# Feed-forward product in fp32 on two row tiles of 64 channels, tokens split by parity

## The chip, the cores and the metric

One Trainium2 chip, one of its cores. The metric is the device time of one execution in microseconds (us); medians are over three runs. The change is judged by the whole time, not by the stage that it touches.

## The reference

Two layers on x of shape (8 images, 64 x 64 tokens, 192 channels), all in fp32. Layer 0 is self-attention over the 4096 tokens of an image with 24 channels per head projection. Layer 1 normalises each token, chooses one of four scan directions per image, and runs a small sequence network along that direction: a product to 384 channels (fc1), a three-tap convolution along the sequence, gelu, and a product back to 192 (fc2).

```python
# layer 0
q, k, v = x @ w_q, x @ w_k, x @ w_v                 # 24 channels each, 4096 tokens
x = gamma * (softmax(q @ k.T) @ v) @ w_o + x
# layer 1
xn = (x - mean) / sqrt(var + eps) * norm_w + norm_b # over 192 channels
dir_idx = argmax(selector(|gradients of xn.mean(-1)|))
seq = scan(xn, dir_idx)                             # rows, columns, or columns backwards
h = seq @ fc1_w.T + fc1_b                           # 192 -> 384
h = depthwise_conv3(h, conv_w) + conv_b             # along the 4096 tokens
x = x + gelu(h) @ fc2_w.T + fc2_b                   # 384 -> 192
```

## The kernel before

Everything of an image stays on the chip. Its 4096 tokens are eight chunks (`NCH`) of `CH` = 512 tokens, a chunk is four tiles (`TC`) of 128. The five engines run programs of their own, written out in order and tied by semaphores; the order of the work is therefore the order of the code in each engine's block. Three stages follow each other per image b:

- **attention(b)**: for each chunk j of queries, `attend` runs over 32 key tiles t, in eight quads. TensorE writes scores (L954) of tile t, ScalarE takes their exponential (L460) into `PE_`, and TensorE sums them with V (`sums_quad`, L918), four key tiles at once on four column tiles of the array. Between them TensorE computes scores in another layout for the maxima of later chunks (L864), which VectorE reduces (L570). Score banks are two (four in the last chunk), so the scores of tile t wait for the exponential of tile t - 2. With each chunk j the rest of chunk j - 1 is done: the sums are copied to `PVS` (L407) and projected (L889), VectorE adds the residual into `X1` and takes statistics, GpSimd makes mean and scale of them, ScalarE normalises four tiles into `XN` behind t = 19, 21, 23 and 25 (L422), TensorE transposes them (`transpose_xn`, L904) and ScalarE copies the result into `XNT` (`copy_xnt`, L412), behind t = 27 and t = 31.
- **turn(b, b + 1)**: the last chunk's output, the choice of direction, and the transposes (L831) and projections (L841) of the next image.
- **feed_forward(b)**: chunk c of the scan. TensorE: `hidden(c)` (L1064) is the fc1 product, for each of `M1` = 3 blocks m of 128 output channels two matmuls over 96 channels each (`XNT` is [96, 2, 4096]), moving 512 tokens into PSUM bank 3 + m. ScalarE copies each block into `HB` with its bias (`hidden_chunk`, L485), makes the middle tap (`middle_tap`, L494) and the gelu (L500) in `T`; VectorE adds the two other taps (L717, L725); TensorE multiplies with W2 (`project_out`, L1100), in two halves. Between these TensorE fits units of scores for the next image (`ahead`, L864), each with its maximum on VectorE. A unit waits until the maximum before it is taken, since they share a bank.

An fp32 product is run by the array in two passes, and the profile counts each pass as a matmul. TensorE's hidden order in the feed-forward is `hidden(2i+2)`, unit, half of `project_out(2i)`, unit, the other half, unit, then the same for 2i+3 and 2i+1. ScalarE's is `middle_tap(2i+1)`, `gelu(2i)`, `hidden_chunk(2i+2)`, then the same for 2i+2, 2i+1 and 2i+3, in a loop of three.

## Time and profile before

| | before |
|---|---|
| median of 3 runs | 2709.18 us (2708.84 to 2715.67) |
| profiled execution, its own time | 2723.49 us |
| its span, first to last instruction | 2720.6 us |
| TensorE busy | 2620.9 us, 96% |
| ScalarE busy | 1951.7 us, 72% |
| VectorE busy | 1879.8 us, 69% |
| GpSimd busy | 405.1 us, 15% |
| mean granted TensorE clock | 0.981 |
| fc1 product (L1064), TensorE busy | 344.7 us in 768 passes |

Busy times are sums over one profiled execution. An engine's share says how full it is on average; what a change is worth depends on which wait ends last in the stage that it touches. Matmuls overlap each other's tails, so the distance of two starts says what a matmul costs, and its own duration does not.

### The profile page before, as it was taken

What the parts mean: (1) busy time and instruction counts of PE and PEld (TensorE: products, weight loads), DVE (VectorE), ACT (ScalarE), POOL (GpSimd) and SP (SyncE); (2) the same over time, 40 slices, a digit from 0 to 9 for tenths busy, and PEclk for the clock granted to TensorE, in tenths of its full rate; (3) what the DMA queues carried; (4) which work ended last, traced back from release to release, by engine and by line L of the source; (5) the groups of instructions that cost most, each with busy time, mean ns of one, the idle gap of its engine ahead of it and who ended that gap; (6) DMA issues with size and microseconds to landing.
All of it is one profiled execution on the core that took longest, in us unless ns stands there. A gap on an engine that the chain in (4) does not pass through costs nothing.

```text
span 2720.6 us, 44533 instructions
## 1 busy us (share of the span) xinstructions
PE 2620.9 (96%) x12668; PEld 1472.3 (54%) x12668; DVE 1879.8 (69%) x2957; ACT 1951.7 (72%) x3323; POOL 405.1 (15%) x1356
## 2 busy tenths in 40 slices
PE   6999999999999999999999999999999999999978
PEld 3455465545755456554565545655466554655536
DVE  4786487865877567784777837787377783787725
ACT  3578766787578875778767777678866778667756
POOL 0012100221012210112001220022200212002220
PEclk9899999999999999999999999999999999999989
DMA  3000301003100121001210012100211002110001
GB/s 102 23 21 22 90 30 41 28 15 90 50 27 22 31 78 46 28 21 30 79 52 22 27 41 66 49 27 20 67 46 44 27 19 80 39 46 20 23 6 47
DMA packets 140931, 111.93 MB, mean 41 GB/s; under 512 B 9547, under 2 KB 135467, under 8 KB 140811
## 3 DMA queue, kind: packets, MB, share of 16 engines
q1 hardware_dynamic: 140810, 110.35, 14.2%
q8 instruction: 73, 1.20, 0.2%
q14 instruction: 48, 0.39, 0.0%
HBM read 51.60 MB, written 25.17 MB: 28 GB/s over the span
## 4 chain that ended last, share of the span: by engine, by line
PE 84%; ACT 8%; issue 3%; DVE 2%; POOL 1%; DMA 1%; SPq 1%; POOLq 0%; ACTq 0%; DVEq 0%; PEldq 0%
PE PS L954 21%; PE PS L918 18%; PE PS L864 17%; PE PS L1100 9%; PE PS L1064 9%; PE PS L889 3%; PE PS L904 3%; PE PS L841 3%; ACT PE_ L460 2%; PE PS L831 2%; ACT T L494 1%; POOL TMP L335 1%; ACT T L500 1%; ACT XN L422 1%; DVE MP L570 1%
## 5 line engine op out<-in xcount | busy, mean ns | idle before, releaser
L570 DVE TENSOR_REDUCE MP<-PS 128x1 f32<-128x1024 f32 (+1 forms) x1024 | 1218.7, 1217 | 368.0 <-PE PS L864 366.9
L460 ACT ACTIVATE PE_<-PS 128x512 f32<-128x512 f32 x2048 | 1108.5, 596 | 358.6 <-PE PS L954 351.1
L954 PE MATMUL PS<-QA,KA 128*128 (+1 forms) x2048 | 737.4, 440 | 22.5 <-ACT PE_ L460 21.8
L864 PE MATMUL PS<-KA,QC 128*128 128x512 f32 (+1 forms) x2048 | 665.9, 430 | 3.0 <-DVE MP L570 2.0
L954 PEld LDWEIGHTS PS<-QA,KA 128*128 128x128 f32 x2048 | 349.9, 190 | 569.1 <-ACT PE_ L460 480.4
L918 PE MATMUL PS<-PE_,V 128*32 128x512 f32 x4096 | 552.6, 612 | 0.0
L864 PEld LDWEIGHTS PS<-KA,QC 128*128 128x128 f32 x2048 | 378.2, 192 | 112.5 <-issue 30.6
L1064 PE MATMUL PS<-XNT,W 96*128 96x512 f32 (+1 forms) x768 | 344.7, 599 | 2.5 <-issue 1.9
L335 POOL TENSOR_TENSOR TMP<-ST 128x4 f32<-128x4 f32 x192 | 35.9, 203 | 1862.8 <-DVE ST L604 1862.8
L1100 PE MATMUL PS<-W,T 128*128 128x192 f32 x1536 | 271.7, 328 | 16.3 <-ACT T L500 12.1
L1100 PEld LDWEIGHTS PS<-W,T 128*128 128x128 f32 x1536 | 251.8, 190 | 40.1 <-ACT T L500 26.2
L1064 PEld LDWEIGHTS PS<-XNT,W 96*128 96x128 f32 x768 | 145.1, 191 | 166.9 <-issue 161.4
L586 DVE RECIPROCAL RS<-PS 128x2 f32<-128x2 f32 x128 | 20.5, 160 | 285.0 <-PE PS L889 285.0
L494 ACT ACTIVATE T<-HB,CB,CW 128x512 f32<-128x512 f32 x192 | 142.5, 804 | 73.9 <-PE PS L1100 72.3
L485 ACT ACTIVATE HB<-PS,FB 128x512 f32<-128x512 f32 x192 | 122.9, 679 | 61.4 <-PE PS L1064 61.4
L918 PEld LDWEIGHTS PS<-PE_,V 128*32 128x32 f32 x4096 | 80.9, 108 | 150.7 <-issue 128.9
L365 POOL TENSOR_TENSOR X<-X,B 128x768 f32 x64 | 116.1, 1815 | 290.0 <-ACT XN L422 290.0
L717 DVE SCALAR_TENSOR_TENSOR T<-HB,CW,T 128x512 f32<-128x512 f32 x192 | 132.5, 745 | 29.8 <-ACT T L494 29.8
L422 ACT ACTIVATE XN<-X,nmr,rstd 128x192 f32 (+1 forms) x256 | 139.2, 550 | 17.2 <-POOL nmr L353 12.9
L335 POOL TENSOR_TENSOR TMP<-TMP,CST 128x4 f32<-128x4 f32 x448 | 136.8, 316 | 15.1
L725 DVE SCALAR_TENSOR_TENSOR T<-HB,CW,T 128x512 f32<-128x512 f32 x192 | 132.9, 747 | 3.6
L841 PE MATMUL PS<-XTC,WQKV 96*96 96x512 f32 x256 | 122.2, 599 | 0.0
(87 smaller groups left out, 1660.0 us busy)
## 6 DMA issues: line engine op xcount, KB each, us to landing
XL<-in_x SPq DMA_DIRECT2D x64, 384.0 KB, 3.7
XR<-in_x SPq DMA_DIRECT2D x64, 384.0 KB, 3.4
out_x<-X SPq DMA_DIRECT2D x64, 384.0 KB, 2.6
QC<-QA SPq DMA_DIRECT2D x208, 64.0 KB, 1.8
QA<-QA SPq DMA_DIRECT2D x64, 128.0 KB, 2.4
KA<-KA SPq DMA_DIRECT2D x64, 128.0 KB, 2.4
QC<-QA SPq DMA_DIRECT2D x8, 384.0 KB, 3.6
W<-in_fc SPq DMA_DIRECT2D x2, 288.0 KB
```

Of the source, the lines that this page charges most:

```text
L335: pool.tensor_tensor(out, x, y, how).then_inc(pool_step, 1)
L422: nc.scalar.activation(XN[:, t, :, 0:HC], X1[:, bass.ds(j * TC + t, 1), :].rearrange("p a (k c) -> p (a k) c", k=2), ACT.Identity, bias=nm ...
L460: nc.scalar.activation(PE_[:, t % PS_SLOTS, :], PS[:, score_bank(j, t), :], ACT.Exp).then_inc(exp_done, 1)
L494: ins = nc.scalar.activation(T[:, s, m, :], HB[:, u, m, 1:CH + 1], ACT.Identity, bias=CB[:, m:m + 1], scale=CW[:, m, 1:2])
L570: nc.vector.tensor_reduce(where, PS[:, bank:bank + 2, :], AX.XY, ALU.max).then_inc(max_done, 1)
L725: ins = nc.vector.scalar_tensor_tensor(T[:, ts, m, :], HB[:, s, m, 2:CH + 2], CW[:, m, 2:3], T[:, ts, m, :], ALU.mult, ALU.add)
L841: ins = nc.tensor.matmul(PS[0:3 * G, 4 + u, :], WQKV[:, k, :], XTC[:, u, k, :], start=(k == 0), stop=(k == 1))
L864: ins = nc.tensor.matmul(PS[:, bank + h, :], QC[:, slot * P:(slot + 1) * P], keys, start=True, stop=True)
L918: ins = nc.tensor.matmul(PS[g * G:(g + 1) * G, 6, :], V[:, t, :], PE_[:, t % PS_SLOTS, :], start=(q == 0), stop=(q == NQ - 1))
L954: nc.tensor.matmul(PS[:, score_bank(j, t), :], KA[:, t * P:(t + 1) * P], QA[:, bass.ds(j * CH, CH)], start=True, stop=True).then_inc(s2_do ...
L1064: ins = nc.tensor.matmul(place(m), W1[:, k, m * P:(m + 1) * P], view(k), start=(k == 0), stop=(k == 1))
L1100: ins = nc.tensor.matmul(PS[:, output_bank(c, h), t * C:(t + 1) * C], T[:, s, m, (2 * h + t) * P:(2 * h + t + 1) * P], W2[:, m, :], start= ...
```

## The change

The 192 channels of fc1 become three blocks of 64 (`KP` = 3, `HR` = 64) and not two of 96. `XNT` is [128, 3, 2048]: the upper 64 partitions hold the tokens with even row + column, the lower 64 those with odd (e = 0 and 1), and W1 lies in both halves of the partitions. A block m is then six matmuls of 64 channels and 256 tokens; for each k the two of e = 0 and 1 stand next to each other in the program and use the upper and the lower rows of the array. They write to different PSUM banks (2 + m // 2 and 4 + m // 2, halves of a bank for m = 0 and 1).

For that, `normalise` writes `XN` without a gap, `transpose_xn` transposes channels 128 to 191 first (64 rows) and channels 0 to 127 second (128 rows), and `copy_xnt` makes six copies of 64 x 256 per chunk (three parts, two sides) and not two of 96 x 512: part 2 behind t = 27, part 0 behind t = 31, part 1 behind t = 0 and t = 1 of the next chunk, before the sums are copied. ScalarE's loop over j and TensorE's loop over i are written out. `hidden_chunk` copies each m in two pieces of 256, every other token of a row, and starts when m = 1 is done. At the start W1 is loaded in four parts instead of one, the load of NBC falls away, norm_w and norm_b are transposed on TensorE, and ScalarE copies the scaled W1 to the lower partitions.

```diff
+HR = P // 2
+KP = C // HR
-        W1 = sb("W1", [HC, 2, DIN])
+        W1 = sb("W1", [P, KP, DIN])
-        XNT = sb("XNT", [HC, 2, L])
+        XNT = sb("XNT", [P, KP, L // 2])
...
-            (NWC[:, :], nwc), (NBC[:, :], nbc), (W1[:, :, :], fc1), (FB1[:, :], fc1b), (CW[:, :, :], cw),
+            (NWC[:, :], nwc), (W1[0:HR, 0], fc1[0:HR, 0]), (W1[0:HC - HR, 1], fc1[HR:HC, 0]),
+            (W1[HC - HR:HR, 1], fc1[0:P - HC, 1]), (W1[0:HR, 2], fc1[P - HC:HC, 1]), (FB1[:, :], fc1b), (CW[:, :, :], cw),
...
         def hidden_bank(m):
-            return 3 + m
+            return 2 + m // 2
+        def hidden(m, e):
+            return PS[:, hidden_bank(m) + 2 * e, (m % 2) * (CH // 2):(m % 2 + 1) * (CH // 2)]
+        def alternate(ap, e):
+            stride = 2 * WW
+            return bass.AP(ap.tensor, ap.offset + e, [ap.ap[0], [stride, RW // 2], [WW + 1 - 2 * e, 2], [2, WW // 2]])
...
+            act.wait_ge(scaled, KP)
+            nc.scalar.activation(W1[HR:P, :, :], W1[0:HR, :, :], ACT.Copy).then_inc(setup, 1)
...
-            def copy_xnt(b, c, k):
-                act.wait_ge(xnt_done, b * (2 * NCH) + c * 2 + (k + 3))
-                nc.scalar.activation(XNT[:, k, :].rearrange("p (w h) -> p w h", h=HH)[:, :, bass.ds(c * RW, RW)],
-                                     PS[0:HC, 7, :].rearrange("p (h w) -> p w h", w=WW), ACT.Copy).then_inc(xnt_a, 1)
+            def copy_xnt(b, c, part, sides=(0, 1)):
+                if part == 2:
+                    act.wait_ge(xnt_done, b * (2 * NCH) + c * 2 + 3)
+                    rows = slice(0, HR)
+                else:
+                    act.wait_ge(xnt_done, b * (2 * NCH) + c * 2 + 4)
+                    rows = slice(part * HR, part * HR + HR)
+                for e in sides:
+                    to = XNT[e * HR:e * HR + HR, part, :].rearrange("p (k w q) -> p q w k", w=2, q=HH // 2)
+                    to = to[:, c * (RW // 2):(c + 1) * (RW // 2)]
+                    ins = nc.scalar.activation(to[:, :, ::-1] if e else to, alternate(PS[rows, 7, :], e), ACT.Copy)
+                if part and 1 in sides:
+                    ins.then_inc(xnt_a, 1)
...
             def turn(b, n):
                 if b is not None:
+                    copy_xnt(b, NCH - 2, 1)
                     copy_sums(b, NCH - 1)
...
-                        if c in (5, 6):
-                            copy_xnt(b, NCH - 1, c - 5)
+                        if c == 5:
+                            copy_xnt(b, NCH - 1, 2)
+                        if c == 6:
+                            copy_xnt(b, NCH - 1, 0)
+                            copy_xnt(b, NCH - 1, 1)
...
-                        if t in (27, 31):
-                            copy_xnt(b, j - 1, 0 if t == 27 else 1)
+                        if t == 27:
+                            copy_xnt(b, j - 1, 2)
+                        if t == 31:
+                            copy_xnt(b, j - 1, 0)
+                        if t in (0, 1) and not (isinstance(j, int) and j == 1):
+                            copy_xnt(b, j - 2, 1, (t,))
...
-                with act.Fori(1, NCH - 1) as j:
+                attend(b, 1, True, True)
+                for j in range(2, NCH - 1):
                     attend(b, j, True, True)
...
                 for m in range(M1):
-                    act.wait_ge(fc1_done, b * (NCH * M1) + c * M1 + (m + 1))
-                    nc.scalar.activation(HB[:, s, m, 1:CH + 1], PS[:, hidden_bank(m), :], ACT.Identity,
-                                         bias=FB1[:, m:m + 1]).then_inc(h_ready, 1)
+                    act.wait_ge(fc1_done, b * (NCH * M1) + c * M1 + (max(m, 1) + 1))
+                    for e in range(2):
+                        ins = nc.scalar.activation(alternate(HB[:, s, m, 1:CH + 1], e), hidden(m, e), ACT.Identity,
+                                                   bias=FB1[:, m:m + 1])
+                    ins.then_inc(h_ready, 1)
...
+            for rows, bank in ((NWB, 1), (NB0, 2)):
+                for k in range(KP):
+                    ins = nc.tensor.transpose(PS[0:HR, bank, k * P:(k + 1) * P], rows[:, k * HR:(k + 1) * HR], ident[:, :])
+            ins.then_inc(turned_rows, 1)
+            pe.wait_ge(by_channel, 2)
...
-            def transpose_xn(b, j, k, rows=HC):
+            def transpose_xn(b, j, k, row=False):
...
+                first, rows = (P, HR + int(row)) if k == 0 else (0, P)
                 for t in range(TC):
-                    ins = nc.tensor.transpose(PS[0:rows, 7, t * P:(t + 1) * P], XN[:, t, k, 0:rows], ident[:, :])
+                    ins = nc.tensor.transpose(PS[0:rows, 7, t * P:(t + 1) * P], XN[:, t, first:first + rows], ident[:, :])
...
-                            for k in range(2):
-                                ins = nc.tensor.matmul(place(m), W1[:, k, m * P:(m + 1) * P], view(k),
-                                                       start=(k == 0), stop=(k == 1))
+                            for k in range(KP):
+                                for e in range(2):
+                                    half = slice(e * HR, e * HR + HR)
+                                    ins = nc.tensor.matmul(place(m, e), W1[half, k, m * P:(m + 1) * P], view(half, k, e),
+                                                           start=(k == 0), stop=(k == KP - 1))
                             ins.then_inc(fc1_done, 1)
...
-                with pe.Fori(0, NCH // 2 - 2) as i:
+                for i in range(NCH // 2 - 2):
```

## Rows read from the trace of the kernel before

**Rows 1.** The page, part 4: shares of the chain that ended last.
```profile
PE 84%; ACT 8%; issue 3%; DVE 2%; POOL 1%; DMA 1%; SPq 1%; POOLq 0%; ACTq 0%; DVEq 0%; PEldq 0%
```

**Rows 2.** The page, part 5: line, engine, shapes, count, busy us, mean ns, idle before.
```profile
L1064 PE MATMUL PS<-XNT,W 96*128 96x512 f32 (+1 forms) x768 | 344.7, 599 | 2.5 <-issue 1.9
L1064 PEld LDWEIGHTS PS<-XNT,W 96*128 96x128 f32 x768 | 145.1, 191 | 166.9 <-issue 161.4
```

**Rows 3.** Windows: length, then PE, PEld, DVE, ACT, POOL busy, clock, DMA.
```profile
327.90:415.00 87.10, 85.46 (x343) 57.96 (x342) 69.72 (x111) 53.56 (x66) 0.00 (x0) 1.00 0.14 42
415.00:627.00 212.00, 207.42 (x1074) 106.94 (x1073) 143.51 (x196) 163.97 (x310) 44.13 (x147) 0.98 0.10 28
```

**Rows 4.** Timeline of TensorE, feed-forward of image 0: start us, duration us, engine, line.
```profile
346.72 2.22 PE L1100 MATMUL PS<-W,T 128*128 128x192 f32 x12 [0.56 <-ACT T L500]
...
351.66 5.33 PE L1064 MATMUL PS<-XNT,W 96*128 x12
...
359.11 0.77 PE L864 MATMUL PS<-KA,QC 128*128 x2
```

**Rows 5.** One line, L918, 431.70 to 431.76: duration ns min/median/max, first and last start.
```profile
L918 PEld LDWEIGHTS PS<-PE_,V x8: 106/108/109, 431.7 to 431.8; 128*32 128x32 f32 x8
L918 PE MATMUL PS<-PE_,V x4: 617/617/617, 431.7 to 431.7; 128*32 128x512 f32 x4
```

**Rows 6.** Timeline of TensorE in the attention of image 1.
```profile
431.07 0.71 PE L954 MATMUL PS<-QA,KA 128*128 128x512 f32 x2
431.71 1.07 PE L918 MATMUL PS<-PE_,V 128*32 128x512 f32 x8
432.71 0.74 PE L954 MATMUL PS<-QA,KA 128*128 128x512 f32 x2
433.28 1.09 PE L864 MATMUL PS<-KA,QC 128*128 128x512 f32 x4
```

**Rows 7.** Timeline of ScalarE, feed-forward of image 0.
```profile
340.35 1.28 ACT L494 ACT_TABLE_LOAD   x1
...
345.19 1.48 ACT L500 ACTIVATE T<-T 128x1536 f32<-128x1536 f32 x1
346.58 1.83 ACT L485 ACTIVATE HB<-PS,FB 128x512 f32<-128x512 f32 x3
```

**Rows 8.** Timeline of VectorE, feed-forward of image 0.
```profile
330.48 0.74 DVE L554 SCALAR_TENSOR_TENSOR KA<-PS,ident,KA 32x512 fp32r<-32x512 f32 x1
...
355.01 2.06 DVE L717 SCALAR_TENSOR_TENSOR T<-HB,CW,T 128x512 f32<-128x512 f32 x3
357.61 1.23 DVE L570 TENSOR_REDUCE MP<-PS 128x1024 f32 x1 [0.53 <-PE PS L864]
```

**Rows 9.** Timeline of ScalarE in the turn after image 0.
```profile
303.46 0.59 ACT L399 ACTIVATE VT<-PS 32x512 f32<-32x512 f32 x1 [0.70 <-PE PS L841]
304.06 0.59 ACT L400 ACTIVATE QA<-PS 32x512 fp32r<-32x512 f32 x1
...
305.27 1.02 ACT L393 ACTIVATE XTC<-PS 96x1024 f32<-96x1024 f32 x1
```

**Rows 10.** Timelines of ScalarE and TensorE, chunks 2 and 3 of attention, image 1.
```profile
495.38 1.08 ACT L460 ACTIVATE PE_<-PS 128x512 f32<-128x512 f32 x2 [0.76 <-PE PS L954]
496.35 0.59 ACT L412 ACTIVATE XNT<-PS 96x512 f32 x1
497.04 1.09 ACT L460 ACTIVATE PE_<-PS 128x512 f32<-128x512 f32 x2
...
498.00 0.69 PE L954 MATMUL PS<-QA,KA 128*128 x2
```

**Rows 11.** Timeline of ScalarE, last chunk of attention, image 0.
```profile
275.79 0.63 ACT L407 ACTIVATE PVS<-PS 128x512 f32<-128x512 f32 x1
...
286.75 0.55 ACT L422 ACTIVATE XN<-X,nmr,rstd 128x192 f32<-128x192 f32 x1 [0.40 <-POOL nmr L353]
```

**Rows 12.** Timeline of the start: the queue of SyncE, TensorE.
```profile
6.60 0.43 SPq L229 DMA_DIRECT2D W<-in_fc  x1
7.07 0.43 SPq L229 DMA_DIRECT2D FB<-in_fc1b  x1
...
12.43 2.72 PE L812 MATMUL PS<-NBC,W 96*128 96x1 f32 x12 [12.43 <-DMA RANK<-in_consts]
```

More of the change, by code:

```diff
@@ L1047, in ahead, with hidden_products, products @@
                         scores_ahead(n, quarter, tiles, bank, free)
-                def hidden(c):
-                    def products(view, place, apart=False):
+                def hidden_products(c):
+                    def products(view, place):
                         for m in range(M1):
-                            pe.wait_ge(h_ready, b * (NCH * M1) + c * M1 + (m + 1))
-                            if n is not None and isinstance(c, int) and c == 0:
-                                if m == 0:
-                                    pe.wait_ge(max_done, n * PAIRS + (2 + 2))
-                                else:
-                                    pe.wait_ge(low_done, n * NCH + (NCH - 2 + m + 2))
-                            if apart:
-                                carry(pe)
-                            for k in range(2):
-                                ins = nc.tensor.matmul(place(m), W1[:, k, m * P:(m + 1) * P], view(k),
-                                                       start=(k == 0), stop=(k == 1))
-                            ins.then_inc(fc1_done, 1)
-                    def bank(m):
-                        return PS[:, hidden_bank(m), :]
-                    def columns(first):
-                        return lambda k: XNT[:, k, bass.ds(first * HH, CH)]
@@ new lines, in products @@
+                            if m != 1:
+                                pe.wait_ge(h_ready, b * (NCH * M1) + c * M1 + (min(m, 1) + m // 2 + (2 if m == 0 else 1)))
+                                if n is not None and c == 0:
+                                    if m == 0:
+                                        pe.wait_ge(max_done, n * PAIRS + (2 + 2))
+                                    pe.wait_ge(low_done, n * NCH + (NCH - 1 + m // 2 + 2))
+                            for k in range(KP):
+                                for e in range(2):
+                                    half = slice(e * HR, e * HR + HR)
+                                    ins = nc.tensor.matmul(place(m, e), W1[half, k, m * P:(m + 1) * P], view(half, k, e),
+                                                           start=(k == 0), stop=(k == KP - 1))
@@ new lines, in products, with by_column, by_row, backwards @@
+                            ins.then_inc(fc1_done, 1)
+                    def by_column(first):
+                        return lambda half, k, e: XNT[half, k, first * (HH // 2):(first + RW) * (HH // 2)]
+                    def by_row(half, k, e):
+                        view = XNT[half, k, :].rearrange("p (k w q) -> p q w k", w=2, q=HH // 2)
+                        view = view[:, c * (RW // 2):(c + 1) * (RW // 2)]
+                        return view[:, :, ::-1] if e else view
+                    def backwards(m, e):
+                        return hidden(m, 1 - e).rearrange("p (w h) -> p w h", h=HH // 2)[:, ::-1, :]
@@ L1074, in hidden @@
                     with pe.If(direction >= 8):
[L1075 removed]
+                        products(by_row, hidden)
                     with pe.Else():
                         with pe.If(direction >= 2):
[L1078 removed]
+                            products(by_column(c * RW), hidden)
                         with pe.Else():
[L1080 to L1081 removed]
+                            products(by_column((NCH - 1 - c) * RW), backwards)
@@ L1115, in feed_forward @@
                     v_by_key(n, NCH - 1)
-                hidden(1)
+                hidden_products(1)
                 if n is not None:
```

46 lines of the change are left out of this document (26 added, 20 removed).

## Prediction

> **What bounds the kernel now.** I read the page first. The chain that ended last is 84% TensorE and 8% ScalarE [rows 1], and the changed line, L1064, has 768 matmul passes, 384 products in fp32 of two passes each, with 344.7 us of busy time [rows 2]. So at first sight every microsecond taken from L1064 is a microsecond of the kernel. A share over the whole run hides stages, so I cut one image into stages next [rows 3]: the feed-forward takes 87.1 us, with TensorE busy for 85.5, VectorE for 69.7 and ScalarE for 53.6; the attention takes 212 us, with TensorE 207.4 and ScalarE 164.0. The change takes work off TensorE in the first and puts work on ScalarE in both. What it is worth is therefore read from the two schedules, on timelines of single pieces.
>
> In the feed-forward the steady order on TensorE is: hidden products of a chunk (12 passes), a unit of scores ahead, half an output product, a unit, the other half, a unit, then the next chunk. The row at 351.66 is a chunk: 5.33 us with the tail of its last pass (0.599 for a pass by itself, [rows 2]), so two passes stand (5.33 - 0.60) / 11 = 0.43 us apart and a chunk costs 12 x 0.43 = 5.15 us. The row at 346.72 shows the other half of the story: there TensorE has sat idle 0.56 us for ScalarE's gelu [rows 4].
>
> **The product itself.** A chunk has now 3 (m) x 3 (k) x 2 (e) products of 256 columns: 18 pairs of passes, one of each pair on the upper and one on the lower 64 rows of the array. Do the two of a pair run at once? No row shows two row tiles. The nearest is L918, which puts four products on four column tiles: its first four passes start within the same 0.1 us, and all eight small weight loads start there too [rows 5]; the four after them start 0.45 us later (a span of 1.07 less 0.617 for one). So tiles have queues of their own, and I take that for row tiles as well. A pair then costs half of 0.43 us, 0.215; 18 of them 3.87 us.
>
> Tiles cost a switch. Two score matmuls and then L918 take 431.07 to 431.71 = 0.64 us; two and then L864, without a change of tiles, 432.71 to 433.28 = 0.57; L918 takes 1.00 to the next start for two passes that alone are 0.86 [rows 6]. Entering and leaving cost 0.07 + 0.14 = 0.21 us. A chunk: 3.87 + 0.2 = 4.05 against 5.15, **1.1 us saved**, 70 us for 64 chunks if all of it were on the path.
>
> Weights could bound a pair. A load of 128 columns has 191 ns [rows 2], one of 32 has 108 [rows 5]: 0.86 ns a column, about 110 ns for 128. There are 36 per chunk now, against 12; two loads in a row fill 0.22 us, which is the pair itself. Bounds: 3.87 us if loads overlap or just fit; 18 x (0.11 + 0.19) = 5.35 if the second tile's load starts only after the first's and its whole 191 ns must pass. I take 3.87, since L918's loads start together.
>
> One rule of the Trainium skill (TensorE: Matmul & The Clock Gate, Part 3: Packing small matmuls) speaks against the change: four row tiles of 32 rows, started within 4 ns of each other, were measured at 3.07 times the speed of one and not at 4. The column tiles of [rows 5] don't show such a loss. If two row tiles lost as much, a pair would take 0.215 x 4 / 3.07 = 0.28 us and a chunk 5.2, an estimate from that page by which the product gains nothing; by the trace it gains 1.1. It stands beside the rival of the slow pair below.
>
> **What of the 1.1 us is on the path.** There are eight chunks per image.
> - Chunks 2, 4 and 6 gain nothing. In the half of ScalarE's loop that goes with them, its work between two output products is a table load, the middle tap, a table load and the gelu, 340.35 to 346.67 = 6.3 us, in series [rows 7], and starts when the output product before it ends. TensorE has only a unit, the hidden chunk and a unit in that time (6.1), and waits already. A shorter chunk waits longer.
> - Chunks 3 and 5 have no table loads ahead of them. VectorE is then next: its first tap ends at 357.07, and its maximum of the unit after the chunk waited from there 0.53 us for TensorE [rows 8]. Brought forward by 1.1, TensorE arrives 0.55 before VectorE is free; the maximum ends at 358.3, and the following unit, which would now be issued at 359.11 - 1.1 = 358.0 [rows 4] and needs that bank, waits 0.3. Gain 0.8 each, **1.6**.
> - Chunks 0 and 1 come before the first gelu. Chunk 0's third m now needs bank 5, where VectorE still reads the last projection until 331.2 [rows 8], so it saves 0.65; chunk 1 saves 1.1. ScalarE's copy starts after m = 1 and ends sooner behind the product. Together the first gelu comes **1.8** earlier; bounds 1.1 and 2.2.
> - Chunk 7: the first output product after it waits for ScalarE's last hidden copy, which waits for a gelu first. Three copies of 512 take 1.83 us, pitch 0.57 [rows 7]. A column costs (1.02 - 0.59) / 512 = 0.84 ns [rows 9], so a copy of 256 has a pitch of 0.57 - 0.215 = 0.355 and six take 2.13 + 0.3. Gain **0.4**; bounds 0 and 1.1.
>
> Sum 3.8 us per image; 5.0 in the last one, which has no units ahead (1.7 + 3 x 1.1). 7 x 3.8 + 5.0 = **31.6 us** gained, bounds 15 and 45.
>
> **What ScalarE pays in the attention.** XNT was written by two copies of 96 x 512 per chunk, now by six of 64 x 256, two of them put behind exp 0 and exp 1 of the next chunk. A copy whose source and target partitions differ from the last one's does not overlap it: VT at 303.46, QA at 304.06, pitch 0.60 for 0.59 of work [rows 9]. At 256 columns that is 0.60 - 0.215 = 0.385. Upper bound of a copy's price: that; lower bound 0.265, the overlapped pitch of the exps (0.48) less 0.215.
>
> After exp 31 the path has one copy (496.35), then exps 0 and 1 at 497.04 and 497.53, ending at 498.13. The fourth scores of the quad, the second of the pair at 498.00, are issued at 498.22 and need exp 1 to be done [rows 10]. The slack is 0.09 us. A copy between exp 0 and exp 1 moves exp 1 by 0.12 (the overlap that is lost) + 0.385, and the two copies after exp 31 move exp 0 by 0.1: 0.6 - 0.09, about **0.55 us** of TensorE's time, and it is not made up, because TensorE has no idle time to give. The copy behind exp 1 I cost at nothing: exps 2 and 3 wait for TensorE's maxima and scores anyway; without that cover it would be another 0.385. In j = 2 to 6: 2.8 per image; lower bound 5 x 0.2 = 1.0.
>
> In the last chunk of attention there are no maxima and ScalarE is full: four exps, then PVS at 275.79, on which the output projection waits, then VectorE and GpSimd, then the first normalise, for which ScalarE sits idle 0.40 us at 286.75 [rows 11]. Two copies ahead of PVS move that whole chain by two times 0.385 and the lost overlaps, 1.05; the copies at its end move the next PVS by 0.3. Together **1.35**; lower bound 0.65. In the turn between images the extra copies fall where ScalarE waits for projections: nothing. Per image 2.8 + 1.35 = 4.15; **33 us** lost, lower bound 13, upper bound 40.
>
> **Start, once.** Two more weight loads by DMA at 0.47 us each; six transposes and six more tiny passes at 2.72 / 12 = 0.23 each, 2.7 [rows 12]; two small copies, a third scaling and the 64 x 1152 copy of W1 on ScalarE, about 1. **4.6 us**, all ahead of the first image. VectorE, GpSimd and the DMAs do otherwise what they did; the unrolled loops cost nothing unless instructions arrive late, which nothing here shows.
>
> **Sum.** 2720.6 - 31.6 + 33 + 4.6 = 2726.6, 6.0 us more than the span. The profiled execution took 2723.5, 14.3 above the median of 2709.2; on the median the forecast is **2715 us**, own range 2702 to 2730: no difference that the measurement tells, by a hair.
>
> **Rivals.**
> - *Cheap copies, faster.* If the copies overlap as the exps do, the attention loses 5 x 0.2 + 0.65 = 1.7 per image, 13 in all, and 31.6 - 13 - 4.6 = 14 us are gained; with the upper bounds at the start of the feed-forward, 20. Time 2693. For: XNT's copy after an exp starts at the overlapped pitch (495.87 to 496.35). Against: the rows at 303.46.
> - *The evacuation takes the gain, slower.* Six strided copies per chunk on ScalarE and VectorE's series leave the odd chunks no gain: it decides from the point where VectorE's series is 0.8 us longer or the hidden copies take over 3.3 us instead of 2.4. Then 1.3 per image is gained, 10 in all: 10 - 33 - 4.6 = 28 slower, 2737. The Trainium skill (TensorEngine Tiling (Array Packing), PSUM Bottleneck) warns that tiling speeds up TensorE and not the emptying of PSUM; the idle of 0.53 says how near VectorE is.
> - *The pair is slow, slower.* With weight loads in series a chunk takes 5.35 + 0.2, 0.4 more than before: some 16 + 33 + 4.6, 2763. With the passes in series, 36 x 0.215 + 0.2 = 7.95, 2.8 more: near 2880.
> - *All of it on the path, faster.* 70 - 33 - 4.6 = 32: 2677. Against: the idle 0.56 at 346.72.
>
> **How the numbers follow.** A difference under 0.3%, 8 us, can't be told from none with this kernel. Chances: forecast 0.36 (faster 0.03, same 0.19, slower 0.14); cheap copies 0.30 (0.24, 0.06, 0); evacuation 0.18 (0, 0.01, 0.17); slow pair 0.09, slower; all on the path 0.07, faster. Faster 0.34, same 0.26, slower 0.40. The range of 2678 to 2748 leaves out the slow pair and the tails of the rest, not quite 2 in 10.
>
> **What would show it.** In the profile after: L1064's passes in pairs at one start, 0.215 apart, a chunk about 4.05 us; TensorE's idle for gelu at chunks 2, 4 and 6 up from 0.5 to 1.6; the fourth scores of the first quad in each attention chunk 0.5 us later behind exp 1, and the attention's 212 us some 4 longer; the first transposes at 25.7 instead of 21.1. I am wrong if pairs start one after the other, if the attention keeps its 212 us, or if the feed-forward's 87.1 us fall by more than 5 or less than 2.

## The result, and the profile after

The kernel after takes **2817.32 us** (median, 2809.72 to 2824.36) against 2709.01 us for the kernel before on the same chip: ratio 1.0388, 95% interval 1.0371 to 1.0406. Both medians are over four executions. It is 108 us slower. The forecast was 2715 and the range ended at 2748. The profiled execution took 2814.51 us with a span of 2812.7 us, 92.1 more than the span before. Its mean granted clock is 0.981, as before, so the clock does not explain the difference.

The page of the kernel after, part 1 (busy us of each engine), part 4 (the chain that ended last), and the lines of part 5 that answer to [rows 1, 2]:

```profile
PE 2611.0 (93%) x14216; PEld 1545.9 (55%) x14216; DVE 1881.1 (67%) x2960; ACT 2139.6 (76%) x3772; POOL 405.2 (14%) x1356
...
PE 53%; ACT 23%; issue 5%; POOL 1%; DVE 1%; DMA 0%; ACTq 0%; SPq 0%; POOLq 0%; DVEq 0%
...
L1115 PE MATMUL PS<-XNT,W 64*128 64x256 f32 x2304 | 268.9, 384 | 10.1 <-ACT XNT L439 9.1
L1115 PEld LDWEIGHTS PS<-XNT,W 64*128 64x128 f32 x2304 | 220.9, 188 | 53.4 <-issue 30.9
L439 ACT ACTIVATE XNT<-PS 64x256 f32<-64x256 f32 x384 | 234.8, 611 | 10.4 <-PE PS L955 4.7
...
L523 ACT ACTIVATE HB<-PS,FB 128x256 f32<-128x256 f32 x384 | 148.5, 492 | 22.1 <-PE PS L1115 22.1
```

TensorE's busy time fell by 10 us and ScalarE's rose by 188. The line to stop at is L439: a copy of 64 x 256 has a mean of 611 ns. It is half as wide as the old copy of 96 x 512, which took 0.59 us [rows 10], and the forecast had allowed it 0.385.

The windows of the kernel after for the feed-forward of image 0 and the attention of image 1, cut at the first pass of the fc1 product and at the first scores (columns as in [rows 3]):

```profile
346.34:428.76 82.42, 77.22 (x530) 66.19 (x531) 67.77 (x107) 56.73 (x89) 0.00 (x0) 1.00 0.14 41
428.76:653.73 224.97, 213.69 (x1078) 106.93 (x1077) 144.35 (x196) 179.47 (x335) 44.16 (x147) 0.98 0.09 27
```

The same marks divide both traces for all eight images; a stage of attention ends where its last scores start (the cuts of [rows 3] are rounder, so its 87.1 is 86.2 here). The 92.1 us of the two spans divide into: start (up to the first scores) +5.7; attention +92.7 (8 x 11.6); turns +18.8, of it 2.3 in each of seven; feed-forward -25.0 (-3.4 on average in the first seven images, -1.5 in the last). A middle chunk of attention, first scores to first scores, j = 2 to 6, took 27.04 us on average before and 28.96 after. These 1.9 us, 40 times, are 77 of the 92.

TensorE's waits show the trade. Before, then after (engine, tile and line, waited for: us in total, times, longest):

```profile
PE PS L954 <- ACT PE_ L460: 21.8, 47, 0.8
...
PE PS L1100 <- ACT T L500: 12.1, 18, 2.0
```

```profile
PE PS L1005 <- ACT PE_ L492: 53.0, 88, 0.8
PE PS L1155 <- ACT T L539: 38.7, 25, 2.9
```

The scores now wait 31 us longer for exponentials; the output product waits 27 us longer for gelus, which is gain of the feed-forward that came to nothing, as the forecast had it for chunks 2, 4 and 6. Only time in which TensorE stood idle is counted here, so the 31 us are a part of what the attention lost.

**The product did what it should.** Feed-forward of image 0 on TensorE, after, to be laid beside [rows 4]:

```profile
356.79 4.16 PE L1115 MATMUL PS<-XNT,W 64*128 64x256 f32 x36
360.88 0.73 PE L914 MATMUL PS<-KA,QC 128*128 128x512 f32 x2
363.27 2.22 PE L1155 MATMUL PS<-W,T 128*128 128x192 f32 x12 [1.67 <-ACT T L539]
...
368.30 4.16 PE L1115 MATMUL PS<-XNT,W 64*128 64x256 f32 x36
372.39 0.73 PE L914 MATMUL PS<-KA,QC 128*128 128x512 f32 x2
```

A chunk is 360.88 - 356.79 = 4.09 us to the next unit (forecast 4.05, before 5.15), and the idle for gelu behind it is 1.67 (forecast 1.6, before 0.56). One line, L1115, in two windows of 20 and 100 ns (duration ns min/median/max, first and last start):

```profile
L1115 PEld LDWEIGHTS PS<-XNT,W x2: 183/183/183, 368.3 to 368.3; 64*128 64x128 f32 x2
L1115 PE MATMUL PS<-XNT,W x2: 480/480/480, 368.3 to 368.3; 64*128 64x256 f32 x2
...
L1115 PE MATMUL PS<-XNT,W x4: 376/376/376, 369.7 to 369.9; 64*128 64x256 f32 x4
```

Both passes of a pair and both weight loads stand within 20 ns; the next pairs start 0.215 us apart (369.703, 369.919, 370.134 in the trace).

**The copies did not.** ScalarE, then TensorE, between two chunks of attention (image 1, after), to be laid beside [rows 10]. "exp 0" and "exp 1" are the exponentials of a chunk's first two tiles:

```profile
513.33 1.24 ACT L439 ACTIVATE XNT<-PS 64x256 f32<-64x256 f32 x2
514.58 0.60 ACT L492 ACTIVATE PE_<-PS 128x512 f32<-128x512 f32 x1
515.20 0.60 ACT L439 ACTIVATE XNT<-PS 64x256 f32<-64x256 f32 x1
515.82 0.60 ACT L492 ACTIVATE PE_<-PS 128x512 f32<-128x512 f32 x1
516.44 0.60 ACT L439 ACTIVATE XNT<-PS 64x256 f32<-64x256 f32 x1
517.07 1.09 ACT L492 ACTIVATE PE_<-PS 128x512 f32<-128x512 f32 x2
518.03 0.61 ACT L426 ACTIVATE PVS<-PS 128x512 f32<-128x512 f32 x1
```

```profile
514.08 1.09 PE L914 MATMUL PS<-KA,QC 128*128 128x512 f32 x4
515.23 0.50 PE L1005 MATMUL PS<-QA,KA 128*128 x1
516.46 0.50 PE L1005 MATMUL PS<-QA,KA 128*128 x1 [0.73 <-ACT PE_ L492]
516.89 1.07 PE L969 MATMUL PS<-PE_,V 128*32 128x512 f32 x8
```

The order is the forecast's: two copies, exp 0, a copy, exp 1, a copy. The pitch is 0.62 everywhere, so exp 1 ends at 516.42, and TensorE sits idle 0.73 us before the scores that need it start at 516.46; the ones ahead, which need exp 0, come only at 515.23, when it has ended. Before, the same two stood in one row, 498.00 0.69 [rows 10], and the sums followed 0.61 us behind the first (at 498.61); now it is 1.66.

### The profile page after: what moved, and what is told of

Same layout as the page of the kernel before. It is cut to its first block, busy times and chain, and to the rows that moved or that the text cites. A ratio compares the mean times of both kernels' runs of the same rounds, so it can differ in the third digit from the quotient of the medians.

```text
span 2812.7 us, 45453 instructions
## 1 busy us (share of the span) xinstructions
PE 2611.0 (93%) x14216; PEld 1545.9 (55%) x14216; DVE 1881.1 (67%) x2960; ACT 2139.6 (76%) x3772; POOL 405.2 (14%) x1356
## 4 chain that ended last, share of the span: by engine, by line
PE 53%; ACT 23%; issue 5%; POOL 1%; DVE 1%; DMA 0%; ACTq 0%; SPq 0%; POOLq 0%; DVEq 0%
PE PS L1005 14%; PE PS L969 11%; PE PS L914 10%; ACT PE_ L492 8%; PE PS L1155 8%; ACT XNT L439 5%; PE PS L1115 4%; PE PS L939 3%; ACT T L533 2%; ACT T L539 1%; PE PS L891 1%; ACT XN L450 1%; PE PS L955 1%; ACT HB L523 1%; POOL TMP L351 1%
## 5 line engine op out<-in xcount | busy, mean ns | idle before, releaser
L1005 PE MATMUL PS<-QA,KA 128*128 (+1 forms) x2048 | 764.0, 448 | 57.0 <-ACT PE_ L492 53.0
L914 PE MATMUL PS<-KA,QC 128*128 128x512 f32 x2048 | 650.8, 421 | 3.8 <-DVE MP L615 2.0
L914 PEld LDWEIGHTS PS<-KA,QC 128*128 128x128 f32 x2048 | 371.7, 192 | 109.5 <-DVE MP L615 26.9
L1115 PE MATMUL PS<-XNT,W 64*128 64x256 f32 x2304 | 268.9, 384 | 10.1 <-ACT XNT L439 9.1
L1115 PEld LDWEIGHTS PS<-XNT,W 64*128 64x128 f32 x2304 | 220.9, 188 | 53.4 <-issue 30.9
L439 ACT ACTIVATE XNT<-PS 64x256 f32<-64x256 f32 x384 | 234.8, 611 | 10.4 <-PE PS L955 4.7
L523 ACT ACTIVATE HB<-PS,FB 128x256 f32<-128x256 f32 x384 | 148.5, 492 | 22.1 <-PE PS L1115 22.1
L450 ACT ACTIVATE XN<-X,nmr,rstd 128x192 f32<-128x192 f32 x256 | 139.2, 550 | 12.1 <-POOL nmr L369 11.3
```

Source lines behind the costliest of these rows:

```text
L439: ins = nc.scalar.activation(to[:, :, ::-1] if e else to, alternate(PS[rows, 7, :], e), ACT.Copy)
L450: nc.scalar.activation(XN[:, t, 0:C], X1[:, bass.ds(j * TC + t, 1), :].rearrange("p a c -> p (a c)"), ACT.Identity, bias=nmr[:, t:t + 1], ...
L523: ins = nc.scalar.activation(alternate(HB[:, s, m, 1:CH + 1], e), hidden(m, e), ACT.Identity, bias=FB1[:, m:m + 1])
L914: ins = nc.tensor.matmul(PS[:, bank + h, :], QC[:, slot * P:(slot + 1) * P], keys, start=True, stop=True)
L1005: nc.tensor.matmul(PS[:, score_bank(j, t), :], KA[:, t * P:(t + 1) * P], QA[:, bass.ds(j * CH, CH)], start=True, stop=True).then_inc(s2_do ...
L1115: ins = nc.tensor.matmul(place(m, e), W1[half, k, m * P:(m + 1) * P], view(half, k, e), start=(k == 0), stop=(k == KP - 1))
```

## The experiments

All compare with the kernel before on the same chip. "Chunk" is the mean of the 40 middle chunks of attention in the profiled execution, first scores to first scores, worked out from the starts in the trace; no stretch at a lower clock falls into any of these chunks. (The expectations speak of medians of the chunk, which lie up to 0.1 higher: 27.14 for the kernel before.) Medians are over two executions in the first three runs, over 4 to 12 in the others, and the last run is a single one.

**Is it the read or the write?** The copy reads PSUM and writes XNT in an odd order at both ends. Three runs take either order away, or both; the tokens then land in other places of XNT, and the output is not the reference's. A third cause would be the move to other partitions, which all three keep.

```diff
+near = PS[rows, 7, e * (CH // 2):(e + 1) * (CH // 2)].rearrange("p (q w k) -> p q w k", q=RW // 2, w=2)
-ins = nc.scalar.activation(to[:, :, ::-1] if e else to, alternate(PS[rows, 7, :], e), ACT.Copy)
+ins = nc.scalar.activation(to[:, :, ::-1] if e else to, near, ACT.Copy)      # read in order
...
+to = XNT[e * HR:e * HR + HR, part, bass.ds(c * (CH // 2), CH // 2)].rearrange("p (q w k) -> p q w k", q=RW // 2, w=2)
+ins = nc.scalar.activation(to, alternate(PS[rows, 7, :], e), ACT.Copy)       # write in order
```

> The changed kernel with one edit: each XNT copy reads 256 columns of PSUM that lie next to each other and not every other one (the tokens then land in the wrong places, so the output is not the reference's); its writes keep their stride. Read theory: the copy of 64 x 256 takes 0.61 us in the changed kernel because of the stride of two in the PSUM read; it falls to about 0.38, a middle chunk of attention from 28.97 to about 27.7, the kernel to some 2735 us. Write theory (the writes with a stride of 32 elements, half of them backwards, cost): nothing changes, 0.61 and about 2815. Shift theory (a copy to other partitions has a floor of 0.6 us at any size): nothing changes either.

> The changed kernel with one edit: each XNT copy writes 256 neighbouring columns and reads PSUM as before with its stride of two (the tokens land in the wrong places, so the output is not the reference's). Read theory: stays at 0.61 us and about 2815. Write theory: falls to 0.38 and some 2735. Shift theory: 0.61.

> The changed kernel with both sides of the XNT copies contiguous (the tokens land in the wrong places, so the output is not the reference's). Read and write theory: 0.38 us a copy, about 2735. Shift theory: 0.61 us and about 2815, and then only the number of copies can help.

Read in order: 2816.99 us (2812.57 to 2821.41), copy 611 ns, chunk 28.97; nothing changed. Write in order: 2742.84 us (2742.39 to 2743.29), ratio 1.0125 (1.0099 to 1.0151), chunk 27.85. Both: 2744.52 us (2742.57 to 2746.47), 1.0131 (1.0104 to 1.0158). The copies' line on the page of the run that writes in order:

```profile
L440 ACT ACTIVATE XNT<-PS 64x256 f32<-64x256 f32 x384 | 144.8, 377 | 11.2 <-PE PS L956 5.4
```

The price is the write's alone: 611 against 377 ns, and neither the read nor the move to other partitions has a part in it. The loop of the copy that runs fastest is the one over k, and neighbours in k stand 64 elements, 256 bytes, apart in XNT (not 32 elements, as the first expectation has it). Such writes are called far writes below.

**Can the order be turned and the layout kept?** The copy's loops are exchanged: it writes runs of four neighbours (the four rows q of a chunk) and takes its elements from PSUM with the jumps.

```diff
+def by_pairs(ap, e):
+    return bass.AP(ap.tensor, ap.offset + e, [ap.ap[0], [2, WW // 2], [WW + 1 - 2 * e, 2], [2 * WW, RW // 2]])
-to = XNT[e * HR:e * HR + HR, part, :].rearrange("p (k w q) -> p q w k", w=2, q=HH // 2)
-to = to[:, c * (RW // 2):(c + 1) * (RW // 2)]
-ins = nc.scalar.activation(to[:, :, ::-1] if e else to, alternate(PS[rows, 7, :], e), ACT.Copy)
+to = XNT[e * HR:e * HR + HR, part, :].rearrange("p (k w q) -> p k w q", w=2, q=HH // 2)
+to = to[:, :, :, c * (RW // 2):(c + 1) * (RW // 2)]
+ins = nc.scalar.activation(to[:, :, ::-1] if e else to, by_pairs(PS[rows, 7, :], e), ACT.Copy)
```

> The changed kernel with the loops of each XNT copy turned: the same elements go to the same places, but the four of a row pair that are neighbours in XNT are written one after the other, and PSUM is read with the long stride instead. Far-write theory (it is writes 256 bytes apart that cost): 0.38 us a copy, and the kernel at the 2743 us of the contiguous writes, with the reference's output. Rival (any write that isn't one run costs, the runs of four save a part): 0.45 to 0.6 us and 2760 to 2815.

2742.22 us (2739.98 to 2745.62), ratio 1.0126 (1.0088 to 1.0164); copy 377 ns, the same as with the write in one piece; chunk 27.85. That is 75 us of the 108. ScalarE, same place in the schedule:

```profile
504.92 0.76 ACT L443 ACTIVATE XNT<-PS 64x256 f32<-64x256 f32 x2
505.69 0.60 ACT L496 ACTIVATE PE_<-PS 128x512 f32<-128x512 f32 x1
506.32 0.38 ACT L443 ACTIVATE XNT<-PS 64x256 f32<-64x256 f32 x1
506.71 0.60 ACT L496 ACTIVATE PE_<-PS 128x512 f32<-128x512 f32 x1
507.33 0.38 ACT L443 ACTIVATE XNT<-PS 64x256 f32<-64x256 f32 x1
507.74 1.08 ACT L496 ACTIVATE PE_<-PS 128x512 f32<-128x512 f32 x2
```

These are close to the forecast's own numbers (0.385 for a copy, 0.12 for the lost overlap): copies 0.38 to 0.41 to the next start, and an exponential ahead of a copy 0.62 instead of 0.5.

**Does the far write cost without the row tiles?** In the kernel before, one line: its copy of 96 x 512 goes through XNT row by row, so that its writes are 256 bytes apart.

```diff
-nc.scalar.activation(XNT[:, k, :].rearrange("p (w h) -> p w h", h=HH)[:, :, bass.ds(c * RW, RW)],
-                     PS[0:HC, 7, :].rearrange("p (h w) -> p w h", w=WW), ACT.Copy).then_inc(xnt_a, 1)
+nc.scalar.activation(XNT[:, k, :].rearrange("p (w h) -> p h w", h=HH)[:, bass.ds(c * RW, RW), :],
+                     PS[0:HC, 7, :].rearrange("p (h w) -> p h w", w=WW), ACT.Copy).then_inc(xnt_a, 1)
```

> The kernel before with the loops of its XNT copy turned: the same elements to the same places, but each write of the 96 x 512 copy stands 256 bytes from the one before, where the kernel before writes runs of eight neighbours. Theory (far writes cost ScalarE about 1.8 ns each against 0.84): a copy takes about 1.07 us in place of 0.59, and the kernel is 10 to 40 us slower. Rival (the price belongs to the moves to other partitions, or to 64 partitions): 0.59 us and no change.

2724.26 us (2723.36 to 2726.31), ratio 1.0044 (1.0029 to 1.0059); chunk 27.38 instead of 27.04. The copy's line on its page:

```profile
L412 ACT ACTIVATE XNT<-PS 96x512 f32 (+1 forms) x128 | 137.1, 1071 | 7.3 <-PE PS L904 5.7
```

594 ns became 1071: (1071 - 594) / 512 = 0.93 ns for each element, and (611 - 377) / 256 = 0.91 in the other kernel. The far write doubles the 0.84 ns of an element [rows 9], in both kernels and at both widths. Only one far distance was tried: no run writes elements 16 to 128 bytes apart, so where the price begins, and whether 256 bytes is a special distance, is not shown.

**How much do the copies cost by number and place?** First the copies of the lower half are left out, with the far write kept (the lower partitions of XNT hold zeros, half the tokens are missing from the product):

```diff
-for e in sides:
+if 1 in sides:
-    to = XNT[e * HR:e * HR + HR, part, :].rearrange("p (k w q) -> p q w k", w=2, q=HH // 2)
+    to = XNT[0:HR, part, :].rearrange("p (k w q) -> p q w k", w=2, q=HH // 2)
```

> The changed kernel with three XNT copies per chunk instead of six: only the side of the even tokens is copied, the one of part 1 behind exp 1, and the lower partitions of XNT are set to zero once (half of the tokens go into the product as zeros). Theory: the loss is all in the number and price of the copies in the attention. Each is still 0.61 us, so the attention has 3 x 0.61 against 2 x 0.59 before, none of them between exp 0 and exp 1: a middle chunk near 27.2 us, the feed-forward keeps its gain of 3.6 per image, and the whole is 2700 to 2720 us. Rival (something else in the change costs, such as the loops written out or the transposes of 128 rows): a middle chunk stays over 28 us and the whole over 2760.

2718.94 us (2709.18 to 2724.02), ratio 1.003 (1.0011 to 1.0049), chunk 27.36. Three far copies in the places left are almost hidden: 0.32 over the kernel before, and most of that turns out below to be something else. Then, on top of the runs of four, both copies of part 1 stand behind exp 1:

```diff
-if t in (0, 1) and not (isinstance(j, int) and j == 1):
-    copy_xnt(b, j - 2, 1, (t,))
+if t == 1 and j > 1:
+    copy_xnt(b, j - 2, 1)
```

> The kernel with runs of four, and the two copies of part 1 both behind exp 1 instead of one behind exp 0 and one behind exp 1. Theory of the forecast (the copy between exp 0 and exp 1 holds the fourth scores, the one behind exp 1 is hidden): exp 1 is back in its place, but PVS moves by both copies, so the output projection is late by about 0.45: a middle chunk 27.6 to 27.9 us, no more than 15 us from the kernel with runs of four. Rival (the projection is covered): a middle chunk 27.3 and 20 us faster.

2731.85 us (2729.41 to 2734.03), ratio 1.0084 (1.0056 to 1.0112), chunk 27.58. So the move saves 0.27 a chunk; it is not yet the price of the copy, because two copies now stand behind exp 1. Then VectorE takes the copies of part 1, and in the next run also those of part 0 in the attention (VectorE's own loop over j is written out for both; the diff is the second's):

```diff
+def copy_part(b, c, part):
+    dve.wait_ge(xnt_done, b * (2 * NCH) + c * 2 + 4)
+    for e in range(2):
...
+        ins = nc.vector.tensor_copy(to[:, :, ::-1] if e else to, by_pairs(PS[part * HR:part * HR + HR, 7, :], e))
+    if part:
+        ins.then_inc(xnt_a, 1)
```

> The kernel with runs of four, and the copies of part 1 inside the attention made by VectorE ahead of its second maximum of the next chunk, not by ScalarE. Theory: what is left of the attention's loss hangs on the two copies among the first exps; without them a middle chunk is 27.2 to 27.4 us, the last chunk of attention as before, and with the feed-forward's gain of 3.6 per image the kernel comes to 2690 to 2705 us, under the kernel before. Rival (VectorE is late with its maxima, or the copies behind exp 27 and 31 cost as much): a middle chunk over 27.6 and 2715 or more.

> The kernel with part 1 on VectorE, and part 0 on VectorE too, behind its last maximum of the chunk, so that ScalarE keeps only the two copies behind exp 27. Theory: the 0.2 us that a middle chunk is still longer than before come from the copies behind exp 31, four halves of work in place of two; VectorE is idle for 0.7 us in most quads. A middle chunk 27.0 to 27.2 us, some 8 to 12 us less in all than with part 1 alone: 2703 to 2712 us, just under the kernel before or level with it. Rival (VectorE's 0.86 us at the end of the chunk makes the next maximum late and TensorE waits for it): a middle chunk 27.4 or more, and over 2720.

Part 1: 2719.13 us (2705.68 to 2724.3), ratio 1.0019 (0.9996 to 1.0041), chunk 27.31. Parts 0 and 1: 2718.85 us (2708.0 to 2724.73), 1.0023 (1.0009 to 1.0037), chunk 27.30. The first reached the chunk that was expected and missed the time, the second missed both. The second has two copies fewer on ScalarE than the first and gains nothing over it; the last 0.26 us a chunk belong to something that is not one of these copies.

**ScalarE's loop.** What is left is that the change writes ScalarE's loop over j out, which the forecast had at nothing. In the trace the first exponential of a quad starts 536 ns (median) behind its scores in the looped chunks of the kernel before, 597 in its chunk 0, which is written out, and 597 in every row-tile kernel so far. Two runs test it: the kernel before with only the loop written out, and the last kernel with the loop back (chunk 1 stays outside, and the reversal of the odd tokens is written on the PSUM side).

```diff
-with act.Fori(1, NCH - 1) as j:        # the kernel before
+for j in range(1, NCH - 1):
     attend(b, j, True, True)
...
-for j in range(2, NCH - 1):            # parts 0 and 1 on VectorE, runs of four
+with act.Fori(2, NCH - 1) as j:
     attend(b, j, True, True)
```

> The kernel before, with one edit: ScalarE's loop over the attention's chunks 1 to 6 stands written out, as the row tiles' copies made it; nothing else of the change. Theory (the residual of about 0.2 us a chunk is the written-out loop): in the looped chunks of the kernel before the first exponential of a pair of tiles follows its scores by 536 ns, in written-out code by 597 ns; with the loop written out all are at 597, four tiles take 3.16 us instead of 3.10, the middle chunk 27.35 to 27.6 us instead of 27.15, and the kernel 2719 to 2730 us. Rival (the residual is the copies' place between the exponentials, or more weight loads and transposes on TensorE): 27.15 us and 2709 us, within 0.3% of the kernel before.

> As the run with parts 0 and 1 of the normalised tokens copied by VectorE and all writes in runs of four, but with ScalarE's chunks 2 to 6 in a loop again, as the kernel before has them. Theory (written-out loop): the middle chunk falls from 27.32 to 27.05 to 27.2 us, and the kernel from 2719 to 2703 to 2712 us, about the time of the kernel before. Rival (copies or TensorE's order): 27.3 us a chunk and 2719 us, no change by the loop.

Written out: 2724.03 us (2722.54 to 2725.86), 1.004 times the kernel before (1.0025 to 1.0055), chunk 27.30. Looped: **2701.14 us** (2697.62 to 2707.22) against 2714.14, ratio 0.996 (0.9945 to 0.9975), chunk 27.07. The loop is worth 0.26 us a chunk one way and 0.23 the other. The whole time fell by more than that: 0.23 in 40 chunks is 9 us, and the two medians with and without the loop, 2701.14 and 2718.85, are 18 apart. Part of the rest is clock: in the profiled executions the mean granted clock is 0.986 with the loop and 0.978 without, and half clock reaches into the last chunk of attention in three images against six. One quad of the kernel before, then of the one written out, scores on TensorE and their exponentials on ScalarE:

```profile
476.25 0.74 PE L954 MATMUL PS<-QA,KA 128*128 x2
...
476.79 1.08 ACT L460 ACTIVATE PE_<-PS 128x512 f32<-128x512 f32 x2 [0.58 <-PE PS L954]
```

```profile
475.15 0.73 PE L954 MATMUL PS<-QA,KA 128*128 x2
...
475.74 1.08 ACT L460 ACTIVATE PE_<-PS 128x512 f32<-128x512 f32 x2 [0.62 <-PE PS L954]
```

0.54 us from scores to exponential in the loop, 0.59 outside of it. Score banks are two, so TensorE waits for that exponential, and a quad in the middle of a chunk has a pitch of 3.16 instead of 3.10 us.

The looped kernel is the first to beat the kernel before, by 13 us or 0.4%. Its windows for the feed-forward of image 0 and the attention of image 1:

```profile
328.89:413.21 84.32, 79.05 (x531) 67.79 (x531) 68.59 (x109) 56.65 (x89) 0.00 (x0) 0.98 0.14 42
413.21:623.25 210.04, 205.39 (x1078) 106.03 (x1076) 152.98 (x221) 161.96 (x311) 44.38 (x147) 1.00 0.10 29
```

The attention is at 210 (212 before), with 162 us of ScalarE as before; the middle chunks are no shorter than before, but this image's last chunk had no stretch at half clock here. The feed-forward is at 84.3 here and at 82.9 in four of the first seven images, 86.2 to 86.3 before. TensorE's wait for gelus is 38.8 in this kernel as well: that part of the shorter product stays lost.

**Where in a chunk the time is lost.** With the loop's part known, the kernel before with its loop written out is the right partner for the row-tile kernels. Laid beside it, score by score (means over the 40 middle chunks, each start counted from the chunk's first scores), the row-tile kernel with runs of four is level for three scores, starts the fourth 0.55 us later, and is still 0.54 late at the end of the chunk. The fourth scores need exp 1, so the 0.55 belongs to the copies ahead of exp 1, and the one behind it costs nothing. With both copies of part 1 behind exp 1 the fourth scores are only 0.03 late, so without the copy between exp 0 and exp 1 the two after exp 31 cost next to nothing; but then the sixth scores are 0.17 late and the seventh 0.25, because two copies behind exp 1 are one too many. Far writes add 0.68 by the fourth scores and another 0.33 at the 31st, behind the two copies after exp 27.

**Do two row tiles need their passes side by side?** The kernel after with the loop over e outside of the one over k: three products of one tile, then three of the other.

```diff
-for k in range(KP):
-    for e in range(2):
+for e in range(2):
+    for k in range(KP):
```

> The changed kernel with the order of the two inner loops of the product turned: for each m first the three matmuls of the upper rows, then the three of the lower rows, so that the two of a pair no longer stand next to each other in the program. Neighbour theory (matmuls start in program order, so only neighbours on different tiles run together): almost all passes one after the other, a chunk of the product 6.5 to 8 us instead of 4.1, the kernel 2930 us or more. Queue theory (each tile takes its next matmul by itself): 4.1 us and no change from about 2815.

One execution: 2828.16 us; the chunk's row on TensorE:

```profile
353.67 4.69 PE L1115 MATMUL PS<-XNT,W 64*128 64x256 f32 x36
358.29 1.19 PE L914 MATMUL PS<-KA,QC 128*128 128x512 f32 x4
```

4.62 us to the next unit, which is neither the 4.09 of pairs nor the 7.95 of tiles that take turns, and lies between the two theories of the expectation. In the trace each tile keeps its pitch of 0.216 us and the two start 0.11 apart; a tile works alone only at the start of the chunk (353.67 to 354.21) and in its last three passes. So the tiles still overlap when their passes stand apart, and the two ends cost the 0.5 us.

## Why the prediction was wrong

- **The product: right.** A pair at one start, 0.215 apart, no bound by weight loads, 4.09 us a chunk for 4.05. The Trainium skill (TensorE: Matmul & The Clock Gate, Part 3) speaks of 3.07 times for four row tiles; carried over to two tiles that made 5.2 us, an estimate. The two tiles here show no such loss.
- **What of it is on the path: right.** 3.4 us per image against 3.8, with the idle for gelu at 1.67. The split fits too: in image 1 the chunk starts give 1.65 for chunks 0 and 1 (forecast 1.8), 1.0 and 0.8 for chunks 3 and 5 (0.8 each), 0.5 for chunk 7 (0.4), and -0.4 for chunks 2, 4 and 6 together (nothing). The last image is a miss: 1.5 for 5.0. It has no units between the products, and in the traces TensorE's waits for gelus there grew from 5.4 to 9.4 us and the wait for its first product from 1.7 to 2.9, so a shorter product only waited longer for ScalarE. Two stretches at a lower clock stand in it besides (granted 0.61 from 2764 to 2768 us and 0.67 from 2784 to 2788), where the kernel before has 1.00.
- **Start: right but for 1 us.** First transposes at 26.28 (forecast 25.7), first scores 5.7 later than before. In the other row-tile traces they come 2.4 to 7.4 later, so this 1 us is within the spread.
- **The copy's price: the step that failed**, "0.60 - 0.215 = 0.385", with the bounds 0.265 and 0.385. It took a copy's time to depend on its width and on the change of partitions alone. The measured pitch was 0.62, far over the upper bound. The rows I took it from write neighbours; these writes stand 256 bytes apart. With runs of four it is 0.38 to 0.41, and the kernel 75 us faster. All that the forecast built on it moved: chunks 2 to 6 lost 1.9 instead of 0.55, and the last chunk 2.1 instead of 1.35 (24.81 against 22.67 on average). In the last chunk stretches at half clock blur this. In images without one it took 22.8 to 22.9 us after and 22.1 with runs of four, and 21.2 in the kernel before with its loop written out (image 0): 1.7 lost at the far price, and 0.9 at the near one, between the forecast's lower bound of 0.65 and its 1.35.
- **The slack of 0.09 and the 0.55 per chunk: right at the near price.** With runs of four a chunk is 27.85, the kernel before with its loop written out 27.30. The difference is 0.55, and all of it arises at the fourth scores, the place that the forecast named. The 0.1 for the copies after exp 31 vanishes by itself in the slack of 0.09, as the two runs with part 1 elsewhere show, and costs only together with the copy behind exp 0. The middle chunk is then told as 27.04, + 0.26 loop, + 0.55 copies, + 1.11 far writes = 28.96. These are differences of neighbouring runs and add up by themselves; what speaks for them is that each arises in its own place.
- **"The unrolled loops cost nothing": wrong** for ScalarE's loop over j, 0.26 us per chunk and 0.4% of the kernel (1.0025 to 1.0055). TensorE's loop over i was not tested by itself.
- **"In the turn between images the extra copies fall where ScalarE waits for projections: nothing": wrong.** Each of seven turns grew by 2.3 us with far writes and by 0.5 without (226.7 against 223.1 us for seven, in the run with runs of four). ScalarE's row there has hardly a gap from 303.46 [rows 9] to 323.46 before, and eight copies now stand where two stood.

Even at the near price the whole would not have been 2715: the kernel with runs of four takes 2742. In the profiled executions the loop is 10 us of this, the turns 4, and the feed-forward gained 17 us and not 31.6, for want of the last image's gain and because of stretches at half clock in four of the others (see the last section).

The rival of the evacuation named the right engine in the wrong stage: the hidden copies into HB kept 0.39 us each (2.3 us for the six of a chunk, where the rival's own mark was 3.3), and the loss was at the copies into XNT. So the warning of the Trainium skill (TensorEngine Tiling (Array Packing), PSUM Bottleneck), that tiling speeds up TensorE and not the emptying of PSUM, holds here in kind: TensorE's chunk fell by 1.1 us and ScalarE's busy time rose by 188 us in all.

A rule of the Trainium skill (SBUF — State Buffer, Door 1, on cachelines) bears on the step that failed: "SBUF has 16-byte cachelines", accesses that each go to a new line pay, and two in a line are enough for the full rate. The runs agree where they can be compared: one fp32 per line takes 611 ns; four per line (16 bytes) and all in one piece take 377; and in HB, where neighbours in a copy stand 8 bytes apart and so fall two to a line, the 384 copies of 256 columns (L523 above) have a mean of 492 ns. The 512 columns took 679 before, and 256 columns fewer should leave 464; the 28 ns on top are far from the 234 of far writes. That 16 bytes is the limit no run here shows. I had asked of the copy into XNT how wide it is and where its partitions lie, and not how far apart its writes are.

## What to carry to other kernels

When a layout is changed for the sake of one engine, write down the stride of the fastest loop of every copy that fills it, at the SBUF side above all: in fp32 keep four neighbours together (two, 8 bytes apart, were nearly as good) and let the PSUM side jump; that was free here. A packing that shortens a product can multiply the copies ahead of it, so price those in each stage where they run, the turns too. When a rest remains, lay the starts of two kernels beside each other one by one: the place where they part names the cause. Treat a written-out loop as a change to be measured, and look at the time from an engine's input to its start in both forms.

## What the runs showed of the hardware beside this

- The far write (256 bytes apart) costs 0.91 to 0.93 ns per element on ScalarE on top of 0.84, at 64 and at 96 partitions; strided reads from PSUM cost it nothing (611 ns either way).
- ScalarE's exponential starts 60 ns later behind its scores in written-out code than in a loop (597 against 536 ns). Why isn't settled: in the code the two differ in where the waits' values come from and in how many instructions there are, and no run separates these. The page's queue for instructions (q8) shows the same 73 packets and 1.20 MB for the kernel before and for the one written out.
- A wait of TensorE can bring a stretch at half clock behind it. In the looped kernel, image 0, windows in the feed-forward (the clock is the third column from the right):

```profile
345.00:345.75 0.75, 0.00 (x0) 0.00 (x0) 0.75 (x3) 0.75 (x1) 0.00 (x0) 1.00 0.00 0
345.75:347.00 1.25, 0.94 (x5) 0.94 (x6) 1.20 (x2) 1.25 (x4) 0.00 (x0) 0.86 0.00 0
347.00:348.00 1.00, 1.00 (x5) 1.00 (x4) 0.00 (x0) 1.00 (x4) 0.00 (x0) 0.50 0.00 0
348.00:350.00 2.00, 2.00 (x8) 1.90 (x7) 0.00 (x0) 0.23 (x1) 0.00 (x0) 0.50 0.00 0
```

  The engine sat idle for 1.67 us for a gelu (up to 346.06) and was granted half clock, 1.2 GHz, from about 346.6 to 350; the image's feed-forward is 1.4 us longer than one without (84.3 against 82.9). The same idle of 1.67 at 363.27 in the kernel after was not followed by it, so the wait alone is not enough. In the ten row-tile kernels with pairs side by side, 35 of the 70 feed-forwards of the first seven images have such a stretch, each time within 1 us of the end of that wait and never behind the later waits of 1.25; in one kernel it is none, in another all seven. In the kernel before and its two variants, with waits of 0.56 at most, there is none in these images. A part of what the shorter product gives is taken back in this way. That the wait brings it is argued from this and not tested by a run.
